# Scratch tensors laid out in 64 adjacent rows, the rotated query stored once and split in the attention, and fp32 logits for the compressed branch

## The chip, the cores and the metric

The kernel runs on one NeuronCore of one Trainium2 chip. The metric is device time in microseconds (us) of one execution, lower is better. TensorE is called PE here, VectorE DVE, ScalarE ACT, GpSimd POOL, and SyncE SP; the last issues most of the DMAs.

## The reference, cut to what matters

```python
xn = layernorm(x)                                   # x [2, 1024, 256]
q = apply_rope((xn @ W_q).reshape(B, T, 32, 64))    # 32 query heads
k = apply_rope((xn @ W_k).reshape(B, T, 8, 64));  v = (xn @ W_v).reshape(B, T, 8, 64)
kc = repeat(k.reshape(B, 8, 16, 64 * 64) @ W_ck, 4);  vc = repeat(v.reshape(...) @ W_cv, 4)
out_c = softmax(q @ kc.T * scale) @ vc              # 16 compressed blocks
out_s = softmax(q @ k.T * scale) @ v                # all 1024 keys
out_w = softmax(where(window of 64, q @ k.T * scale, -inf)) @ v
g = softmax(xn @ W_gate)
s = (g_c * out_c + g_s * out_s + g_w * out_w) @ W_o
return x + s * silu(ffn(xn))                        # ffn: 4-bit weights, gelu gate
```

Every batch has 1024 tokens and every group of four query heads shares one key and value head.

## The kernel before, in words

Everything is float32. Where precision is wanted from the fast matmul format (`F32R`), a value is split in a high part (a copy rounded to that format) and a low part (the value minus the high part), and three products stand for one: high by high, low by high, high by low. The function `three` lists them. All scratch tensors in DRAM (`q_scr`, `k_scr`, `c_scr`, `r_scr`, `vc_scr`, `o_scr`) are written by one stage and read by a later one. The stages follow each other, each a block with a program for every engine; a stage begins when all engines have ended the one before, and each waits for its stores.

**Dense stages.** `norm_and_weights` normalises x and unpacks the feed-forward weights, `mlp_phase` computes the gate `g_t`, `kv_phase` computes keys and values. Rotation works on even and odd elements apart (`e` = 0 or 1): the projection gives two PSUM tiles, DVE multiplies each with cosine and sine (`tu`), POOL adds the two (`ab`), ACT copies the sum to the high part and DVE subtracts for the low part, and both go to `k_scr[n, b, part, e, row, t]`.

**compress_phase.** SP loads all keys in 16 DMAs (L656, L657) to `kx`, whose 128 partitions hold part and element (`l`, `e`, `i`). PE first computes the compressed values from `v_all` and `wide` (L670), then, when `wc` is split and all of `kx` is there, the compressed keys in 128 matmuls (L679). DVE copies them to `kc_all` as high parts (L712) and low parts (L716).

**query_phase.** 32 steps `j`, for eight groups `g`, two batches `b` and two halves of the tokens. Each engine runs a software pipeline over the steps, with the later parts of step j some steps behind its projection (lags L_SPLIT 1 to L_OUT 6). PE projects (L855: 12 matmuls of 512 columns), DVE rotates (L1044), POOL sums (`q_ab`, L954), ACT splits off `qh` (L1000), POOL `ql` (L931), and SP stores both to `q_scr[g, b, part, e, row, t]` (L802). For the compressed branch PE multiplies `kcb`, the block diagonal form of the compressed keys, with `qh` and `ql` (L870), ACT copies the result (`lc`, L995), PE transposes it (L883), DVE and ACT do the softmax over 16 blocks (L1052, L1056, L1004, L1023 to L1031), PE transposes the probabilities (L892), ACT copies them (`pc`, L1010), and PE multiplies with `vcb`, the block diagonal compressed values, in two matmuls that use one PSUM bank in turn (L837). ACT copies each (L976) and SP stores it to `c_scr` (L818). POOL copies `kcb` for each batch and group (L946), and SP loads `vcb` (L811), each in four pieces. On SP, one step issues the store of `qh`, that of `ql`, the `vcb` loads of every other step, and the stores to `c_scr`, in this order, and each waits for its data.

**attention_phase.** 512 units `u`, each 128 queries of one head against 1024 keys. Eight units are one stage `y` of the loads: one pair of heads and one half of the tokens. PE works in rows of two units: `score` for u and u+1 (L1217: 12 matmuls, each pair on rows 0 to 63 and 64 to 127 of the array), `turn` (L1225: transposes of the probabilities of a unit ten back), `values` (L1241), and `turn` of the next unit. DVE takes the maximum (L1314) and the window (L1317), ACT the exponential (L1272), POOL shifts and mixes the window part (`shift`, `mix`: L1374, L1385 to L1396) once every four units (a quarter `q`). ACT and DVE copy the transposed probabilities (L1280, L1338); PE can't transpose the next half before such a copy (`t_free`). The reciprocals of the sums (`r_q`) are turned on DVE once a stage (L1333), stored to `r_scr`, and read back broadcast over 64 partitions each (`r_sb`, L1172); with them DVE scales the result of a stage (`scale`, L1345), POOL adds the compressed part (`final`, L1401), and SP stores it (`o_scr`).

The order on SP for stage y is written out:

```python
if y + 2 < NB:
    sp.wait_ge(s_ready, 8 * (y + 1))
    load_qa(y + 2)
    if y % 4 == 3 and y // 4 + 2 < 2 * HKV:
        load_k(y // 4 + 2)
...
if 1 <= y < NB + 1:
    store_r(y - 1)
    load_c(y - 1)
    load_r(y - 1)
if y >= 2:
    store_o(y - 2)
```

`load_qa` issues eight DMAs of 128 KB, `load_k` four. Each has a source of 2 x 32 rows of 2 KB (`e`, `i`) and a destination of 64 partitions.

**out_phase** multiplies with W_o, gates, transposes and adds x.

## Time and profile before

| | us |
|---|---|
| median of 3 runs (lowest, highest) | 3126.4 (3125.43, 3129.82) |
| the profiled execution: time | 3122.5 |
| its span, first to last instruction | 3120.4 |
| PE, DVE, ACT, POOL busy | 2370.3, 1801.9, 1411.3, 1013.1 |
| query stage, from 587.2 to 1076.3 | 489.1 |
| attention, first score to last, 1110.9 to 2979.9 | 1869.0 |

Busy time is the time in which an engine had an instruction in work; PE's ends are modelled, so PE busy is not PE at its peak. The mean clock granted to PE was 0.864 of its full rate, which stands for a mix of its two levels, 1.2 and 2.4 GHz.

### The profile page before, as it was taken

Reading aid. Unit: us, or ns where it says so; the run is one execution under the profiler, and the core shown is the slowest. Engines: PE = TensorE matmul, PEld = TensorE weight load, DVE = VectorE, ACT = ScalarE, POOL = GpSimd, SP = SyncE. Lnnn points to the kernel's source line nnn. Section 1 sums busy time; section 2 is a strip of 40 time slices with the busy share of each in tenths; the row PEclk is TensorE's granted clock in tenths of the full one; section 3 lists DMA queues with packets and bytes.
Section 4 is the critical chain, followed back from the end, with each engine's and each line's share of the span. In section 5 each row is a group of like instructions: output and inputs, shape, how many; then the busy total and the mean of one; then the engine's idle time right before and its main releaser. Section 6 shows DMA issues by size and latency. Waiting matters only on the chain. (4 is left out here: it accounts for less than half of the span.)

```text
span 3120.4 us, 40129 instructions
## 1 busy us (share of the span) xinstructions
PE 2370.3 (76%) x14497; PEld 1658.8 (53%) x14497; DVE 1801.9 (58%) x2714; ACT 1411.3 (45%) x2471; POOL 1013.1 (32%) x1378
## 2 busy tenths in 40 slices
PE   4999982766667448778778778778779778778889
PEld 4777761533334125555556556456556455556567
DVE  9776640244444146666657657567667566666645
ACT  1343330122222235556546556456556456556653
POOL 0000030333333024434434444334434344344420
PEclk7899996678777569889889889889889889889999
DMA  2000063122232211211121221211211211212246
GB/s 84 1 1 1 0 177 119 73 104 102 101 117 106 83 51 63 71 68 67 67 70 65 71 71 63 70 66 68 71 67 68 70 67 68 70 64 70 72 130 194
DMA packets 140009, 234.90 MB, mean 75 GB/s; under 512 B 28336, under 2 KB 36912, under 8 KB 139312
## 3 DMA queue, kind: packets, MB, share of 16 engines
q1 hardware_dynamic: 139824, 232.47, 21.6%
q8 instruction: 112, 1.84, 0.2%
q14 instruction: 73, 0.60, 0.1%
HBM read 153.72 MB, written 78.71 MB: 74 GB/s over the span
## 5 line engine op out<-in xcount | busy, mean ns | idle before, releaser
L1225 PE MATMUL ps<-ident_sb,prob 128*128 128x128 f32 x4096 | 609.1, 292 | 356.5 <-ACT pt L1280 356.5
L1225 PEld LDWEIGHTS ps<-ident_sb,prob 128*128 128x128 f32 x4096 | 464.8, 147 | 573.0 <-ACT pt L1280 369.1
L1272 ACT ACTIVATE prob<-ps,nmax 128x1024 f32<-128x1024 f32 x512 | 571.2, 1116 | 428.5 <-DVE wl L1317 428.3
L1314 DVE TENSOR_REDUCE nmax<-ps 128x1 f32<-128x1024 f32 x512 | 623.9, 1219 | 134.4 <-PE ps L1217 128.7
L1280 ACT ACTIVATE pt<-ps 128x512 f32<-128x512 f32 x768 | 460.5, 600 | 358.9 <-PE ps L1225 358.5
L1241 PE MATMUL ps<-pt,v_all 128*64 128x256 f32 x4096 | 500.8, 387 | 0.9 <-DVE pt L1338 0.9
L1217 PE MATMUL ps<-k_hi,qa 64*128 64x512 f32 x2048 | 431.9, 459 | 60.2 <-DMA qa<-q_scr 52.7
L1374 POOL TENSOR_TENSOR wl<-wl,nmax_w 128x768 f32<-128x768 f32 x128 | 187.7, 1466 | 606.6 <-DVE nmax_w L1355 606.6
L1241 PEld LDWEIGHTS ps<-pt,v_all 128*64 128x64 f32 x4096 | 273.0, 137 | 158.5 <-issue 47.1
L1217 PEld LDWEIGHTS ps<-k_hi,qa 64*128 64x128 f32 x2048 | 215.3, 206 | 154.0 <-DMA qa<-q_scr 55.3
L1338 DVE COPY pt<-ps 128x512 f32<-128x512 f32 x256 | 177.1, 692 | 205.0 <-PE ps L1225 205.0
L1396 POOL TENSOR_TENSOR prob<-prob,wl 128x192 f32<-128x192 f32 (+1 forms) x512 | 278.3, 575 | 10.0
L1345 DVE TENSOR_TENSOR o_t<-ps,r_sb 128x512 f32<-128x512 f32 x64 | 44.3, 692 | 380.9 <-DMA r_sb<-r_scr 377.0
L1217 PE MATMUL ps<-k_lo,qa 64*128 64x512 f32 x1024 | 223.4, 431 | 0.0
L837 PE MATMUL ps<-pc,vcb 64*128 64x512 f32 x128 | 95.0, 830 | 156.5 <-DMA vcb<-vc_scr 100.9
L1391 POOL TENSOR_TENSOR wl<-wl,ratio 128x768 f32<-128x768 f32 x128 | 187.8, 1467 | 0.0
L1385 POOL TENSOR_TENSOR ratio<-sums,recs 128x4 f32<-128x4 f32 x128 | 25.4, 199 | 478.3 <-DVE recs L1325 478.3
L1044 DVE TENSOR_TENSOR q_tu<-ps,rot_q_sb 128x1024 f32<-128x1024 f32 x64 | 75.4, 1219 | 179.9 <-PE ps L855 179.9
L976 ACT ACTIVATE c_st<-ps 128x512 f32<-128x512 f32 x64 | 38.2, 597 | 293.7 <-PE ps L837 212.0
L1317 DVE TENSOR_TENSOR wl<-ps,mask_a_sb 128x192 f32<-128x192 f32 (+1 forms) x512 | 170.5, 333 | 0.0
L954 POOL TENSOR_TENSOR q_ab<-q_tu 128x1024 f32<-128x1024 f32 x32 | 75.7, 2365 | 226.4 <-DVE q_tu L1044 163.6
L1298 ACT ACTIVATE wl<-wl 128x768 f32<-128x768 f32 x128 | 108.2, 845 | 65.6 <-POOL wl L1374 65.6
(163 smaller groups left out, 3390.1 us busy)
## 6 DMA issues: line engine op xcount, KB each, us to landing
qa<-q_scr SPq DMA_DIRECT2D x512, 128.0 KB
q_scr<-qh SPq DMA_DIRECT2D x32, 512.0 KB, 2.8
q_scr<-ql SPq DMA_DIRECT2D x32, 512.0 KB, 2.8
c_scr<-c_st SPq DMA_DIRECT2D x64, 256.0 KB, 2.3
c_sb<-c_scr SPq DMA_DIRECT2D x64, 256.0 KB, 9.9
r_sb<-r_scr SPq DMA_DIRECT2D x128, 128.0 KB, 2.9
o_scr<-o_t SPq DMA_DIRECT2D x64, 256.0 KB, 3.0
o<-o_scr SPq DMA_DIRECT2D x64, 256.0 KB, 3.0
```

Source lines behind the costliest of these rows:

```text
L1217: ins = pe.matmul(ps[:, 2 * (u % 2) + half, :], lhs, k_part[rows, b, :], start=(k < 2), stop=(k >= 4))
L1225: ins = pe.transpose(ps[:, 4 + half, (cc % 4) * P:(cc % 4 + 1) * P], prob[:, v % NU, cc * P:(cc + 1) * P], ident[:])
L1241: ins = pe.matmul(ps[D * h:D * h + D, 6 + y % 2, (q % 2) * 2 * P:(q % 2 + 1) * 2 * P], v_all[:, TJ * b + cc, D * g:D * g + D], pt[:, q % 2 ...
L1272: act.activation(prob[:, u % NU], ps[:, s0:s0 + 2, :].rearrange("p a n -> p (a n)"), ACT.Exp, bias=nmax[:, u % NU:u % NU + 1], accum_out=s ...
L1280: act.activation(pt_view(v, half), t_view(half), ACT.Copy).then_inc(t_free[half], 1)
L1298: act.activation(wl[:, q % 4], wl[:, q % 4], ACT.Exp).then_inc(w_exp, 1)
L1314: dve.tensor_reduce(nmax[:, u % NU:u % NU + 1], src, X, ALU.max, negate=True).then_inc(max_done, 1)
L1317: dve.tensor_tensor(dst[:, lo:WW], src[:, P * j - WIN + lo:P * j + P], mask_a[:, lo:WW], ALU.add)\
L1338: dve.tensor_copy(pt_view(v, 1), t_view(1)).then_inc(t_free[1], 1)
L1374: pool.tensor_tensor(w4, w4, nmax_w[:, q % 4].unsqueeze(2).broadcast_to([P, 4, WW]), ALU.add).then_inc(w_shift, 1)
L1391: ch.link(pool.tensor_tensor(w4, w4, ratio[:, q % 4].unsqueeze(2).broadcast_to([P, 4, WW]), ALU.mult))
L1396: pool.tensor_tensor(dst, dst, w4[:, n, lo:WW], ALU.add).then_inc(comb, 1)
```

## The change

`k_scr` and `q_scr` are laid out with the row before `e`, so that the 64 rows (i, e) of a head are adjacent, and every load names them as one dimension of 64. The `kx` loads become 32 of 64 partitions each; W_ck is loaded in one DMA with its rows in their own order. Compressed keys stay fp32: `kc_all` and `kcb` hold no low part, and `kcb` and `vcb` are built once, for all groups, at the start of the query stage. The query stage stores the rotated sum `ab` itself, once per step. The logits of the compressed branch come from `ab` as stationary operand, in eight fp32 matmuls per step straight in the transposed form, so `lc` and its transposes go; probabilities are written twice side by side, their transposes give `pc` on 128 partitions, and the two `compressed` matmuls take rows 0 to 63 and 64 to 127 and a PSUM bank each. ACT issues the stores to `c_scr`, SP keeps those of the sums. The loops are written out instead of running as loops in hardware. In the attention `load_q` brings the sums to `qf` in four DMAs a stage, ACT makes the high part (`q_high`, once in eight units, after the copies) and POOL the low part (`q_low`, after `shift`). In SP's program for a stage the sums come first, then the reciprocals, and the key loads with their wait for the scores after these.

```diff
-    q_scr = dram("q_scr", [HKV, B, 2, 2, P, T], F32)
-    k_scr = dram("k_scr", [2, B, 2, 2, P, T], F32)
+    q_scr = dram("q_scr", [HKV, B, P, 2, T], F32)
+    k_scr = dram("k_scr", [2, B, 2, P, 2, T], F32)
...
-                        src = k_scr[g // 4, b, :, :, 32 * (g % 4):32 * (g % 4) + 32, :].rearrange("l e i t -> (l e) i t")
-                        sp.dma_start(f32(kx[:, 2 * g + b, :]), src).then_inc(x_in, 16)
+                        for part in range(2):
+                            src = k_scr[g // 4, b, part, 32 * (g % 4):32 * (g % 4) + 32].rearrange("i e t -> (i e) t")
+                            sp.dma_start(f32(kx[D * part:D * part + D, 2 * g + b, :]), src).then_inc(x_in, 16)
...
-                        dve.tensor_copy(kc_all[32 * h:32 * h + 32, e, 0, :], ps[32 * e:32 * e + 32, 7, 0:NK]).then_inc(kc_hi, 1)
-                for e in range(2):
-                    for h in range(4):
-                        dve.wait_ge(kc_hi, 4 * e + h + 1)
-                        dve.tensor_tensor(kc_all[32 * h:32 * h + 32, e, 1, :], ps[32 * e:32 * e + 32, 7, 0:NK],
-                                          f32(kc_all[32 * h:32 * h + 32, e, 0, :]), ALU.subtract).then_inc(kc_lo, 1)
+                        dve.tensor_copy(kc_all[32 * h:32 * h + 32, e, :], ps[32 * e:32 * e + 32, 7, 0:NK])
...
+            L_LT, L_PROB, L_PT, L_C, L_OUT, L_STORE = 2, 3, 4, 5, 6, 7
...
+                sp.wait_ge(zeroed, 1)
+                vc = vc_scr.rearrange("m p d -> (m p) d").rearrange("(g n) d -> n g d", n=NBLK)
+                for h in range(REP):
+                    r = D * (h // 2) + NBLK * h
+                    sp.dma_start(vcb[r:r + NBLK, :, D * (h % 2):D * (h % 2) + D], vc).then_inc(vcb_in, 16)
+                for j in range(NJ):
+                    g, b, half = place(j)
+                    sp.wait_ge(q_sum, j + 1)
+                    sp.dma_start(q_scr[g, b, :, :, half * CH:(half + 1) * CH], ab[:, j % 4]).then_inc(q_stored[j % 4], 16)
...
+                def logits(j):
+                    g, b, half = place(j)
+                    pe.wait_ge(q_sum, j + 1)
+                    if j == 0:
+                        pe.wait_ge(kcb_ready, REP)
+                    if j >= 1:
+                        pe.wait_ge(c_shift, j)
+                    for t in range(4):
+                        for e in range(2):
+                            ins = pe.matmul(ps[:, 4, t * D:(t + 1) * D], ab[:, j % 4, e, t * P:(t + 1) * P], kcb[:, B * g + b, e, :],
+                                            start=(e == 0), stop=(e == 1))
+                    ins.then_inc(lt_ready, 1)
...
+                def compressed(j):
...
+                    for hp in range(2):
+                        rows = slice(D * hp, D * hp + D)
+                        ins = pe.matmul(ps[:, 6 + hp, :], vcb[rows, B * g + b, :], pc[rows, j % 2, :], start=True, stop=True)
+                    ins.then_inc(cc_ready, 1)
+
+                for s in range(NJ + L_C):
+                    if live(s):
+                        project(s)
+                    if live(s - L_LT):
+                        logits(s - L_LT)
+                    if live(s - L_PT):
+                        turn(s - L_PT)
+                    if live(s - L_C):
+                        compressed(s - L_C)
...
+                        for n in range(2):
+                            dve.tensor_tensor(prob_c[:, j % 2, :, n * D:(n + 1) * D].rearrange("p t (h n) -> p t h n", h=REP),
+                                              blocks(), per_head(1).unsqueeze(3).broadcast_to([P, 4, REP, NBLK]),
+                                              ALU.mult).then_inc(c_prob, 1)
...
-                def load_qa(y):
+                def load_q(y):
                     g, b, pair = stage(8 * y)
                     hf = y % 2
+                    if y >= 2:
+                        sp.wait_ge(q_lo, y - 1)
                     for h in range(2):
                         r = 32 * (2 * pair + h)
-                        for part in range(2):
-                            src = q_scr[g, b, part, :, r:r + 32, hf * CH:(hf + 1) * CH]
-                            for half in range(2):
-                                sp.dma_start(f32(qa[D * half:D * half + D, hf, h, part]), src).then_inc(qa_in[hf], 16)
+                        src = q_scr[g, b, r:r + 32, :, hf * CH:(hf + 1) * CH].rearrange("i e t -> (i e) t")
+                        for half in range(2):
+                            sp.dma_start(qf[D * half:D * half + D, hf, h], src).then_inc(qf_in[hf], 16)
...
+                load_q(0)
                 load_k(0)
-                load_qa(0)
                 sp.dma_start(mask_a[:], a["mask_a"]).then_inc(const_in, 16)
-                load_qa(1)
+                load_q(1)
                 load_k(1)
                 for y in range(NB + 2):
                     if y + 2 < NB:
-                        sp.wait_ge(s_ready, 8 * (y + 1))
-                        load_qa(y + 2)
-                        if y % 4 == 3 and y // 4 + 2 < 2 * HKV:
-                            load_k(y // 4 + 2)
...
+                        load_q(y + 2)
                     if 1 <= y < NB + 1:
                         store_r(y - 1)
                         load_c(y - 1)
                         load_r(y - 1)
+                    if y < NB and y % 4 == 3 and y // 4 + 2 < 2 * HKV:
+                        sp.wait_ge(s_ready, 8 * (y + 1))
+                        load_k(y // 4 + 2)
...
+                def q_high(y):
+                    act.wait_ge(qf_in[y % 2], 64 * (y // 2 + 1))
+                    need(act, s_ready, 8 * (y - 1))
+                    act.activation(qa[:, y % 2, 0], qf[:, y % 2], ACT.Copy).then_inc(q_hi, 1)
...
+                    if u % 8 == 0 and live(u + 8):
+                        q_high(u // 8 + 1)
...
+                def q_low(y):
+                    pool.wait_ge(q_hi, y + 1)
+                    pool.tensor_tensor(qa[:, y % 2, 1], qf[:, y % 2], f32(qa[:, y % 2, 0]), ALU.subtract).then_inc(q_lo, 1)
...
                     shift(q)
+                    if q % 2 == 0 and q // 2 + 1 < NB:
+                        q_low(q // 2 + 1)
```

## Rows read from the trace of the kernel before

**Rows 1.** The page, part 1: busy us (share of the span) and instructions.

```profile
PE 2370.3 (76%) x14497; PEld 1658.8 (53%) x14497; DVE 1801.9 (58%) x2714; ACT 1411.3 (45%) x2471; POOL 1013.1 (32%) x1378
```

**Rows 2.** Table by stage: stretch, length, busy time of each engine, clock, DMA share, GB/s.

```profile
453.57:542.82 89.25, 28.63 (x129) 26.43 (x129) 4.63 (x4) 8.15 (x7) 0.00 (x0) 0.68 0.33 114
542.82:587.20 44.38, 36.90 (x128) 27.07 (x128) 6.66 (x16) 0.00 (x0) 0.00 (x0) 0.50 0.02 9
587.20:1076.30 489.10, 315.73 (x960) 180.21 (x960) 190.49 (x256) 120.37 (x209) 179.76 (x149) 0.76 0.28 108
1076.30:1110.88 34.58, 0.00 (x0) 0.00 (x1) 0.00 (x0) 0.00 (x0) 0.10 (x1) 0.50 0.14 49
1110.88:2979.90 1869.02, 1492.13 (x11040) 1021.17 (x11040) 1205.93 (x1840) 1066.76 (x1897) 790.85 (x1200) 0.90 0.19 67
...
3015.70:3120.40 104.70, 93.39 (x416) 76.90 (x416) 57.42 (x76) 44.22 (x68) 0.00 (x0) 0.94 0.63 201
```

**Rows 3.** What L1345 waits for, and the longest wait of SP's queue.

```profile
  DMA r_sb<-r_scr: 377.0, 61
...
SPq L1172 <- DMA r_scr<-r_t: 417.0, 64, 8.7
```

**Rows 4.** SP's queue in order of time, one stage of the attention.

```profile
1869.53 13.19 SPq L1149 DMA_DIRECT2D qa<-q_scr  x8
...
1894.57 1.14 SPq L1172 DMA_DIRECT2D r_sb<-r_scr  x2
...
1896.38 13.30 SPq L1149 DMA_DIRECT2D qa<-q_scr  x8
```

**Rows 5.** Stretches with `qa` loads, with `kx` loads, and in `kv_phase`; columns as in rows 2.

```profile
1876.00:1880.00 4.00, 4.00 (x23) 2.91 (x22) 2.49 (x6) 2.09 (x5) 2.70 (x2) 0.65 0.13 50
...
490.00:500.00 10.00, 0.00 (x0) 0.00 (x0) 0.00 (x0) 0.00 (x0) 0.00 (x0) 0.50 0.26 104
...
395.00:400.00 5.00, 4.76 (x11) 3.79 (x12) 0.19 (x1) 0.00 (x0) 5.00 (x1) 0.50 0.87 367
```

**Rows 6.** Groups of the query stage: shapes, count, busy us, mean ns, idle before.

```profile
L837 PE MATMUL ps<-pc,vcb 64*128 64x512 f32 x128 | 95.0, 830 | 156.5 <-DMA vcb<-vc_scr 100.9 <-ACT c_st L976 30.0 <-ACT pc L1010 24.1
...
L1044 DVE TENSOR_TENSOR q_tu<-ps,rot_q_sb 128x1024 f32<-128x1024 f32 x64 | 75.4, 1219 | 179.9 <-PE ps L855 179.9
L931 POOL TENSOR_TENSOR ql<-q_ab,qh 128x1024 fp32r<-128x1024 f32 x32 | 75.2, 2349 | 37.3 <-ACT qh L1000 37.3
...
L1000 ACT ACTIVATE qh<-q_ab 128x1024 fp32r<-128x1024 f32 x32 | 33.4, 1044 | 13.3 <-POOL q_ab L954 13.3
```

**Rows 7.** Order of time in `compress_phase`: start, us, instructions.

```profile
453.57 66.50 SPq L657 DMA_DIRECT2D kx<-k_scr  x16
...
483.28 4.63 DVE L705 TENSOR_TENSOR wc<-wc_raw,wc 128x1024 fp32r<-128x1024 f32 x4 [37.86 <-ACT wc L694]
...
583.37 3.55 DVE L716 TENSOR_TENSOR kc_all<-ps,kc_all 32x256 fp32r<-32x256 f32 x8
```

**Rows 8.** fp32 passes with 128x128 weights: L670 in order of time; a stretch of L320 (3 columns).

```profile
453.62 28.30 PE L670 MATMUL ps<-v_all,wc_wide 128*128 128x128 f32 x128 [0.94 <-PEq L483]
...
56.00:62.00 6.00, 6.00 (x30) 6.00 (x29) 5.93 (x6) 0.00 (x0) 0.00 (x0) 0.50 0.13 12
```

**Rows 9.** Attention without a stall: two rows of PE as a stretch, then PE, ACT, POOL.

```profile
1818.29:1829.34 11.05, 11.05 (x90) 7.64 (x89) 9.29 (x14) 8.37 (x17) 5.38 (x9) 1.00 0.14 51
...
1818.29 0.50 PE L1217 MATMUL ps<-k_hi,qa 64*128 64x512 f32 x2
...
1819.89 1.09 PE L1225 MATMUL ps<-ident_sb,prob 128*128 128x128 f32 x8
...
1820.64 0.60 ACT L1280 ACTIVATE pt<-ps 128x512 f32<-128x512 f32 x1 [1.83 <-PE ps L1225]
...
1829.03 0.20 POOL L1385 TENSOR_TENSOR ratio<-sums,recs 128x4 f32<-128x4 f32 x1 [4.31 <-DVE recs L1325]
```

**Rows 10.** One `compressed` matmul, two passes, at full clock, order of time.

```profile
852.83 1.12 PE L837 MATMUL ps<-pc,vcb 64*128 64x512 f32 x2
```

More of the change, by code:

```diff
@@ L821, in _ @@
                 for n in range(4):
-                    sp.wait_ge(q_stored[n], 2 * 16 * (NJ // 4))
-                for hp in range(2):
-                    sp.wait_ge(cc_stored[hp], 16 * NJ)
+                    sp.wait_ge(q_stored[n], 16 * (NJ // 4))
             @blk.tensor
             def _(pe):
-                def compressed(it, k, hp):
-                    j, m, g, b, half, past = place(it, k, L_OUT)
-                    if half == 0 and hp == 0:
-                        pe.wait_ge(vcb_in[b], 64 * (g + 1))
-                    pe.wait_ge(pc_out, j + 1)
-                    if hp == 1:
-                        pe.wait_ge(cc_out[0], j + 1)
-                    elif past(1):
-                        pe.wait_ge(cc_out[1], j)
-                    pe.matmul(ps[:, 7, :], vcb[0:D, b, hp, :], pc[:, m % 2], start=True, stop=True).then_inc(cc_ready[hp], 1)
@@ L894, in _, with project @@
-                steps(pe, step)
-            def w_view(g, kt):
-                return raw[:, kt, bass.ds(g * REP * D, REP * D)].rearrange("p (h i e) -> p e h i", h=REP, e=2)
-            def splits(it, k, on):
-                return on(0) and k % 4 == 2 and not (isinstance(it, int) and it == NJ // 8 - 1 and k == 6)
-            def buffer_free(eng, j, m, n4, past):
-                if past(4):
-                    eng.wait_ge(q_stored[m % 4], 32 * n4)
-                    eng.wait_ge(lc_ready, j - 3)
+                def project(j):
+                    g, b, half = place(j)
+                    if j % 4 == 0:
+                        pe.wait_ge(wql_done, g + 1)
+                    if j >= 2:
+                        pe.wait_ge(q_rot, j - 1)
+                    cols = slice(b * T + half * CH, b * T + (half + 1) * CH)
+                    for e in range(2):
+                        n = 0
+                        for kt in range(KT):
+                            for w, x in three(kt, wq[0][:, g % 2, kt, e, :], wq[1][:, g % 2, kt, e, :],
+                                              xh[:, kt, cols], xl[:, kt, cols]):
+                                ins = pe.matmul(ps[:, 2 * (j % 2) + e, :], w, x, start=(n == 0), stop=(n == 5))
+                                n += 1
+                    ins.then_inc(q_ready, 1)
@@ L1015, in _, with per_head, blocks @@
                 ch = Chain(dve, c_chain)
-                def step(it, k, on):
-                    if on(L_PROB):
-                        j, m, g, b, half, past = place(it, k, L_PROB)
+                dve.wait_ge(q_in, 16)
+                def per_head(n):
+                    return mc[:, n, :].rearrange("p (t h) -> p t h", t=4)
+                def blocks():
+                    return ec[:].rearrange("p (t h) n -> p t h n", t=4)
+                for s in range(NJ + L_PROB):
+                    if live(s - L_PROB):
+                        j = s - L_PROB
+                        g, b, half = place(j)
                         dve.wait_ge(c_exp, j + 1)
```

340 lines of the change are left out of this document (113 added, 227 removed).

## The prediction

> **What bounds the kernel now.** I read the busy time first, then one table by stage, then inside each stage the waits and the order of time. No engine is full: PE, the busiest, works for 76% of the span [rows 1], so the stages must be read one by one. The table by stage [rows 2] shows where PE stands idle: 89 us around the load of `kx`, 489 us of query stage with PE busy for 316, 35 us with nothing at all, and 1869 us of attention with PE busy for 1492.
>
> In the attention the reader should start from VectorE. Before L1345 it waits for `r_sb` 61 times, 377 us in all, and the queue on SP spends 417 us at L1172 waiting for the store of `r_t` [rows 3]. The queue in order of time shows why [rows 4]: the eight loads of `qa` occupy it from 1869.53 to 1882.7, only then is the small store issued, and its landing is seen at 1894.57, after 11.7 us. The two `r_sb` loads follow, then the eight loads of the next stage. From 1869.53 to 1896.38 that is a closed ring of 26.8 us, and in it the queue waits for no computing engine. So the attention is bound by its loads, not by PE. They are slow because they use little of the DMA: a stretch of `qa` loads has a busy share of 0.13 at 50 GB/s, two sixteenths; the `kx` loads have 0.26 at 104 GB/s, four sixteenths; a stretch with wide loads reached 0.87 and 367 GB/s [rows 5]. Two and four are the sizes of the outermost dimension of those two sources (e; part and e).
>
> In the query stage PE has no long stretch without a hole. It waits 101 us for `vcb` loads [rows 6], which stand in SP's program behind the waits for `qh` and `ql`.
>
> **The change, part by part.** All sums are against the profiled execution (span 3120.4, 2.1 us around it).
>
> *kx (L656).* 8.39 MB, now as 32 loads of 64 rows of 4 KB. At 367 GB/s they take 23 us, at half that 46; with 2 to 3 us for landing they are in between 479 and 502, from 453.57. PE also needs `wc`, ready at 483.28 + 4.63 = 487.9 [rows 7]. I take 488.0 for the first L679 matmul instead of 542.85: -54.8 (bounds -41 and -55). Its 128 passes, 36.9 us, ran at 0.50 clock although PE was busy throughout [rows 2]. PE will have been idle for 5 us before it, so I leave it; at the full clock it would be -18, the low end.
>
> *kc_all.* Eight subtractions go, 3.55 us on the path, as the eight casts before them [rows 7]: -3.6.
>
> *Query stage, 489.1 us.* Per step one store of sums remains, the split (L1000, 1.04 us; L931, 2.35 us, [rows 6]), the copy of `lc` and its four transposes go, the `vcb` loads become four at the start. PE's own step is then: 12 projection matmuls at 0.23 = 2.8 (the output stage, nearly all of the same form, has 416 in 93.39 us, 0.224 each [rows 2]); 8 fp32 logit matmuls; 4 transposes, 0.6; two `compressed` matmuls, now in separate row halves and banks: one took 1.12 for its two passes [rows 10], so 1.1 if they run side by side, 2.1 if not (L1217's halves do: 12 matmuls of 512 columns in 1.6 us [rows 9]). An fp32 matmul is recorded as two passes, so the logits are 16 passes with 128x128 weights and 64 columns. Such passes took 28.30 / 128 = 0.221 with 128 columns, and 0.207 with 3 columns at half clock (29 weight loads in 6.00 us), which would be 0.104 at full [rows 8]. 64 columns lie between: 0.18, so 2.9 (1.7 to 3.5). Four waits add about 0.3 each. Sum: 8.5 us at full clock. At half: 5.1 + 3.5 + 1.0 + 2.1 + 1.0 = 12.7. VectorE needs two L1044 (2.4 [rows 6]), three small passes of 0.42, L1026 (0.2 to 1.5), the reciprocal and two L1031: 6.7 at most, so PE sets the pace; GpSimd has 2.4 and ScalarE under 3. The stage now has a mean clock of 0.76 [rows 2], about half its time at each level, which would give 10.1; with fewer holes I expect about 0.9, which gives 9.1. I take 9.6 (7.9 to 12.7). From the first projection to the last: 31 x 9.6 = 298. Before it GpSimd clears a larger `vcb`, then `wql`: 3.6 in place of 4.0. After it the chain of the last step: projection 2.8, two logits 6, shift, exp and normalisation 4.6, turn, copies and `compressed` 4, store 3, handovers and waits 7: 28, where 67 are spent now. Stage: 330, so -159.5 (bounds -63 to -213).
>
> *Start of the attention, 34.6 us.* Now four `q` loads stand first: 2.2 to issue, 2.9 to land (what a 128 KB `r_sb` load took), then split on ScalarE 1.0 and GpSimd 2.35; `k` lands meanwhile: 9 us. -25.6.
>
> *Attention, 1869.0 us.* Loads of `q` are half the bytes; at wide speed 512 KB take under 3 us per stage, not 21. The order in the queue also changes: `load_q` waits only for `q_lo`, long past, so the store of `r_t` is issued when turned (row 8y+2), five rows of about 5.5 us before L1345 wants it, for a chain of about 8 us. The 377 us of waiting go. What is late next is PE: where no stall falls, two rows, from the score group at 1818.29 to the next but one, take 11.05 us, with PE busy throughout at clock 1.00 [rows 9]: 5.52 a row. One stage is four such rows, 22.1; with 0.3 for L1345 between two peaks, 22.4. The new work hides: the 1.04 on ScalarE stands after the copies of a row with no window exp, where ScalarE now idles 1.82; the 2.35 on GpSimd stands after `shift` of an even quarter, where it idles 4.31 [rows 9]. Without that cover each would cost PE at most its own length, 64 x 3.4 = 217 us together. 64 x 22.4 = 1434: -435 (22.1 to 24.5 per stage: -455 to -301).
>
> Tail, output stage, MLP and keys stay. Sum: -54.8 - 3.6 - 159.5 - 25.6 - 435.0 = -678.5. 3120.4 - 678.5 + 2.1 = 2444; the median of the runs lies 3.9 over the profiled execution (3126.4 to 3122.5), so 2448.
>
> The Trainium skill, TensorE: Matmul & The Clock Gate, section LDWEIGHTS, gives a weight load as columns / 1.2 in ns, 107 for 128 columns. By it the logits are 1.7 us at full clock and 31 steps are 37 us shorter; the 0.207 at half clock agrees if it halves, the 0.221 at full clock does not, and the sum stays between them.
>
> **Rivals.**
> 1. *A new wait in the attention* (0.15). The splits disturb the in-order queues: ScalarE's copies release PE's transposes, and GpSimd's `mix` feeds them. For: ScalarE and GpSimd are coupled to PE in every row. Against: both holes are larger than the work. Full price 217: 2665; half of it, 2556.
> 2. *The query stage stays slow* (0.17). Logits are light work; the clock stayed at 0.50 through L679's 128 thin passes while PE was busy [rows 2]. All steps at 12.7: +96, 2544. Against: the projections at 0.23 are in every step.
> 3. *The loads don't spread* (0.04): 64 adjacent rows still run on two engines. `kx` at 50 GB/s needs 168 us: +133; the start +14; the attention keeps its gain, since 10.5 us of `q` fit in 22. 2595. No plain 64-row load is in the trace. The Trainium skill, DMA: Bandwidth & Descriptors, section on why a DMA increments its semaphore by 16, says the number of engines is the largest up to 16 that divides the slowest dimension of both sides; the shares of two and four sixteenths agree, and it would give 16 here, hence the small chance.
> 4. *Slower than before* (0.01): the clock is at half through the whole attention. A row then takes up to 11.0 us, 256 rows 2826: +1390, 3838. It decides from 5.6 + 678 / 256 = 8.2 us a row. Against it: 0.90 on average with all the stalls [rows 2], and 1.00 in the stretch without one [rows 9].
> 5. *Better than my sum* (0.08): L679 at full clock and steps of 7.9: 2377.
>
> **How the numbers follow.** The likeliest case, 0.55, has its own range 2395 to 2510. Rivals 2 and 5 and half of rival 1 and 3 lie within 2370 to 2600; what is left out is about 0.15. A measurement of this kernel tells apart about 0.2%, 6 us; only rival 4 is on that side. Faster 0.98, same 0.01, slower 0.01.
>
> **What would show it.** DMA share above 0.6 during `kx`, L679 starting near 488; L1345 not waiting for `r_sb`; score groups 5.5 to 5.7 apart at clock 1.00 and 22 to 23 us a stage; a query step near 9.6, PE busy over 85% of it. The prediction is wrong if L1225 waits for ScalarE or GpSimd once a stage, or if logit passes take over 0.22 us.

## The result and the profile after

The changed kernel takes 2304.8 us (median of 4 runs, 2300.7 to 2306.8) beside 3127.9 of the kernel before on the same chip: ratio 0.7367, 95% interval 0.7354 to 0.7380. The forecast was 2448 with a range from 2370 to 2600. The direction was right, but the gain is 137 us larger than forecast in the profiled executions, and the time lies 65 us under the low end.

The busy time of each engine over the whole span of the changed kernel, to be read beside [rows 1]:

```profile
PE 2160.4 (94%) x14689; PEld 1579.8 (69%) x14689; DVE 1768.1 (77%) x2738; ACT 1415.7 (61%) x2471; POOL 1078.0 (47%) x1348
```

PE has gone from 76% to 94% of a shorter span. The same table by stage as [rows 2]: `kx` load, `kc` matmuls, query stage, start of the attention, attention, output stage:

```profile
457.56:497.90 40.34, 28.63 (x129) 26.45 (x130) 4.63 (x4) 8.16 (x7) 0.00 (x0) 0.90 1.00 230
497.90:538.50 40.60, 36.90 (x128) 27.05 (x128) 3.33 (x8) 0.00 (x0) 0.00 (x0) 0.50 0.08 33
538.50:752.70 214.20, 201.96 (x1152) 154.21 (x1152) 166.62 (x288) 66.95 (x145) 94.86 (x54) 0.97 0.45 169
752.70:760.80 8.10, 0.00 (x0) 0.00 (x0) 0.00 (x0) 1.06 (x1) 2.46 (x2) 0.50 0.56 168
760.80:2163.90 1403.10, 1391.41 (x11040) 964.49 (x11040) 1200.16 (x1841) 1123.39 (x1960) 938.60 (x1263) 0.99 0.21 66
2199.60:2304.70 105.10, 93.93 (x416) 77.14 (x416) 57.29 (x76) 44.16 (x68) 0.00 (x0) 0.94 0.64 200
```

Against [rows 2], each stage's own length before minus after gives the account:

| part | forecast | measured | missed by |
|---|---|---|---|
| stages ahead of `kx` | 0 | +4.0 | +4.0 |
| `kx` (89.3 to 40.3) | -54.8 | -48.9 | +5.9 |
| `kc` and its copies (44.4 to 40.6) | -3.6 | -3.8 | -0.2 |
| query stage (489.1 to 214.2) | -159.5 | -274.9 | -115.4 |
| start of the attention (34.6 to 8.1) | -25.6 | -26.5 | -0.9 |
| attention (1869.0 to 1403.1) | -435.0 | -465.9 | -30.9 |
| rest | 0 | +0.3 | +0.3 |
| sum | -678.5 | -815.7 | -137.2 |

So five sixths of the miss are one term, the query stage. One of its steps in order of time (start, us, instructions), from its first projection matmul to the first of the next step:

```profile
640.14 0.50 PE L792 MATMUL ps<-xh,wqh 128*128 128x512 f32 x1
...
642.79 0.39 PE L792 MATMUL ps<-xl,wqh 128*128 128x512 f32 x1
643.01 1.89 PE L806 MATMUL ps<-kcb,q_ab 128*128 128x64 f32 x16
644.74 0.60 PE L816 MATMUL ps<-ident_sb,prob_c 128*128 128x128 f32 x4
645.28 1.13 PE L829 MATMUL ps<-pc,vcb 64*128 64x512 f32 x4
646.34 0.50 PE L792 MATMUL ps<-xh,wqh 128*128 128x512 f32 x1
```

From one start to the next, the 16 logit passes take 1.73 us, 0.108 each; the transposes 0.54; the two `compressed` matmuls, four passes, 1.06 together, so they do run side by side ([rows 10] had one alone in 1.12); the next projection follows without a hole. The step is 6.20 us long, with 2.87 of projections. The first projections of the first and of the last step start at 541.78 and 726.94, so over the stage a step takes 185.16 / 31 = 5.97 us on average; the first steps lack the parts that follow with a lag. (The 6.04 in the expectations below was taken with a later matmul of the last step; it is 0.07 too long.) The same stretch, with the granted clock of 0.98 behind the busy times:

```profile
541.78:726.94 185.16, 184.19 (x1049) 142.62 (x1049) 154.86 (x260) 52.54 (x116) 87.56 (x50) 0.98 0.43 163
```

What PE waits for, from the query stage to the end of the attention (us in total, times, longest):

```profile
PE ps L1127 <- POOL qa L1323: 13.2, 1, 13.2
PE ps L1127 <- ACT prob L1182: 9.3, 7, 2.3
PE ps L792 <- POOL wql L855: 7.2, 2, 7.0
PE ps L1135 <- ACT pt L1190: 2.4, 4, 0.9
PE ps L829 <- ACT c_st L898: 2.3, 3, 1.3
```

Those are 34 us in 1630, and the two largest single ones are the two starts. No wait for `r_sb` or `vcb` is left.

### The profile page after: what moved, and what is told of

It reads as the page before. It is cut to its first block and busy times, and to the rows that moved or that the text cites. A ratio compares the mean times of both kernels' runs of the same rounds, so it can differ in the third digit from the quotient of the medians.

```text
span 2304.7 us, 39560 instructions
## 1 busy us (share of the span) xinstructions
PE 2160.4 (94%) x14689; PEld 1579.8 (69%) x14689; DVE 1768.1 (77%) x2738; ACT 1415.7 (61%) x2471; POOL 1078.0 (47%) x1348
## 5 line engine op out<-in xcount | busy, mean ns | idle before, releaser
L1135 PEld LDWEIGHTS ps<-ident_sb,prob 128*128 128x128 f32 x4096 | 438.9, 141 | 195.0 <-issue 156.0
L1135 PE MATMUL ps<-ident_sb,prob 128*128 128x128 f32 x4096 | 560.7, 280 | 4.5 <-ACT pt L1190 4.5
L1127 PE MATMUL ps<-k_hi,qa 64*128 64x512 f32 x2048 | 395.8, 422 | 22.5 <-POOL qa L1323 13.2
L1127 PEld LDWEIGHTS ps<-k_hi,qa 64*128 64x128 f32 x2048 | 195.1, 186 | 104.1 <-issue 43.9
L1127 PE MATMUL ps<-k_lo,qa 64*128 64x512 f32 x1024 | 204.0, 393 | 0.0
L589 POOL MEMSET wc_wide<- 128x8192 f32 x1 | 6.9, 6926 | 396.8 <-POOLq L368 396.8
L1323 POOL TENSOR_TENSOR qa<-qf,qa 128x1024 fp32r<-128x1024 f32 x64 | 152.1, 2376 | 5.6 <-ACT qa L1195 5.6
L422 ACT ACTIVATE v_all<-ps 128x512 f32<-128x512 f32 x64 | 38.3, 598 | 175.3 <-PE ps L397 175.3
L1273 DVE TENSOR_REDUCE nmax_w<-wl 128x4 f32<-128x768 f32 x128 | 122.0, 953 | 4.4
```

Of the source, the lines that this page charges most:

```text
L1127: ins = pe.matmul(ps[:, 2 * (u % 2) + half, :], lhs, k_part[rows, b, :], start=(k < 2), stop=(k >= 4))
L1135: ins = pe.transpose(ps[:, 4 + half, (cc % 4) * P:(cc % 4 + 1) * P], prob[:, v % NU, cc * P:(cc + 1) * P], ident[:])
L1323: pool.tensor_tensor(qa[:, y % 2, 1], qf[:, y % 2], f32(qa[:, y % 2, 0]), ALU.subtract).then_inc(q_lo, 1)
```

## The experiments

**Which part freed the attention.** The layout, the place of the sums in the queue and the halved bytes were changed together. The first experiment is the kernel before with the layout alone (`k_scr` and the load of W_ck are changed in the same way):

```
-    q_scr = dram("q_scr", [HKV, B, 2, 2, P, T], F32)
+    q_scr = dram("q_scr", [HKV, B, 2, P, 2, T], F32)
-                            src = k_scr[g // 4, b, part, :, 32 * (g % 4):32 * (g % 4) + 32, cols]
+                            src = k_scr[g // 4, b, part, 32 * (g % 4):32 * (g % 4) + 32, :, cols].rearrange("i e t -> (i e) t")
-                            src = q_scr[g, b, part, :, r:r + 32, hf * CH:(hf + 1) * CH]
+                            src = q_scr[g, b, part, r:r + 32, :, hf * CH:(hf + 1) * CH].rearrange("i e t -> (i e) t")
```

> The kernel before, with only the layout of the scratch changed, so that all loads of k and q are of 64 adjacent rows; q still split in the query stage and stored twice, eight q loads a stage, the old order in SP's queue. If the two and four sixteenths were the cause of the attention's ring (theory A), eight q loads now take some 5 us instead of 13, the store and the two loads of sums some 6 more, the ring is done about when PE has done its work, and the attention falls from 1869 us to between 1403 and 1500; kx gives 49, the start of the attention some 20, the query stage stays at 489. Total 2590 to 2690 us. If the place of the sums in the queue was the cause (theory B), the attention stays over 1700 and the total over 2900 us.

Measured: 2601.1 us (2598.0 to 2601.5), ratio 0.8323 (0.8305 to 0.8341). Its attention, and what PE still waits for in its query stage:

```profile
1056.30:2460.00 1403.70, 1393.68 (x11040) 966.15 (x11040) 1200.24 (x1841) 1063.57 (x1897) 791.39 (x1200) 0.99 0.30 89
```

```profile
PE ps L836 <- DMA vcb<-vc_scr: 98.1, 14, 7.6
PE ps L836 <- ACT c_st L975: 35.9, 19, 4.9
PE ps L836 <- ACT pc L1009: 24.2, 17, 1.6
```

1403.7 us against 1403.1 of the changed kernel: the layout alone gives the whole gain of the attention, with eight loads a stage and the old order. Theory A holds. Of the gain of 823 us, 521 (3122.4 to 2601.1 on this chip) are the layout's; the rest is in the query stage, whose waits stand here as they were. That stage was 504.2 us long in this run (542.2 to 1046.4), 15 us more than before, though the expectation had it at 489; why is not shown.

The next two undo one part each in the changed kernel. First the old order:

```
+                        sp.wait_ge(s_ready, 8 * (y + 1))
                         load_q(y + 2)
+                        if y % 4 == 3 and y // 4 + 2 < 2 * HKV:
+                            load_k(y // 4 + 2)
...
                     if 1 <= y < NB + 1:
                         store_r(y - 1)
```

> The changed kernel with the queue order of before in the attention (wait for the stage's scores, then q and k loads, then the sums). Theory A: loads are short enough that the order hardly matters: 2305 to 2330 us, waits for the sums under 30 us in all. Theory B: the order gave the gain: 2400 us or more, with waits of VectorE for r_sb back in every stage.

Measured: 2304.4 us (2299.3 to 2306.1): no difference. In SP's queue the four loads of a stage now occupy 2.4 us, and the sums go out right behind them:

```profile
816.68 2.36 SPq L1059 DMA_DIRECT2D qf<-q_scr  x4
819.09 0.57 SPq L1070 DMA_DIRECT2D r_scr<-r_t  x1
819.70 0.47 SPq L1074 DMA_DIRECT2D c_sb<-c_scr  x1
821.26 1.10 SPq L1082 DMA_DIRECT2D r_sb<-r_scr  x2
```

From the first load to the end of the `r_sb` issues are 5.7 us; in [rows 4], with eight narrow loads, the same took 26.2. Then the narrow loads with the new order:

```
-    q_scr = dram("q_scr", [HKV, B, P, 2, T], F32)
+    q_scr = dram("q_scr", [HKV, B, 2, P, T], F32)
-                        src = q_scr[g, b, r:r + 32, :, hf * CH:(hf + 1) * CH].rearrange("i e t -> (i e) t")
+                        src = q_scr[g, b, :, r:r + 32, hf * CH:(hf + 1) * CH]
```

> The changed kernel with q stored and loaded as before in its layout (outermost dimension of two), new queue order. Rows of q meet other rows of k here, so the scores are not the reference's; every instruction stays. Theory A in its strict form (each load must be wide): four loads of 10 us or more in all put the sums behind them again, 2400 us or more. Theory B (the order gave the gain): the loads hide in a stage of 22 us, 2305 to 2320 us. If both e2 and this one stay at 2305, either part alone would have done.

Measured: 2317.1 us (2313.8 to 2322.0), some 12 more. In the profiled execution, the longest of the four, the first scores wait 22.6 us instead of 13.2, and from the first score to the last are 1409.6 us instead of 1402.9:

```profile
PE ps L1127 <- POOL qa L1323: 22.6, 1, 22.6
PE ps L1127 <- ACT prob L1182: 11.0, 5, 4.7
```

Theory A in its strict form falls. So either remedy would have been nearly enough in the attention: wide loads with the old order, or half the bytes in narrow loads of `q` with the new order. Together they do not add up. Whether the order or the halved bytes does it in the second case was not separated.

**Does the split hide?** Both its halves done twice over:

```
+                    act.wait_ge(q_one, y + 1)
+                    act.activation(qa[:, y % 2, 0], qf[:, y % 2], ACT.Copy).then_inc(q_hi, 1)
...
+                    pool.wait_ge(q_two, y + 1)
+                    pool.tensor_tensor(qa[:, y % 2, 1], qf[:, y % 2], f32(qa[:, y % 2, 0]), ALU.subtract).then_inc(q_lo, 1)
```

> The changed kernel with both halves of the split in the attention done twice over, one after the other (1.04 us more on ScalarE, 2.35 more on GpSimd, per stage of 22 us). If they hide in the idle time of both engines (theory A): 2305 to 2312 us. If they lengthen the row in which they stand (my first rival): up to 64 x 3.4 = 217 us more, 2350 us or above.

Measured: 2308.4 us (2306.4 to 2311.1). Its attention as a stretch:

```profile
760.80:2163.90 1403.10, 1390.53 (x11034) 963.95 (x11032) 1199.53 (x1840) 1183.09 (x2023) 1085.14 (x1326) 0.99 0.21 65
```

GpSimd has 147 us and ScalarE 60 us more than in the same stretch of the changed kernel. From the first score to the last are 1404.5 us instead of 1402.9, and the first scores wait 16.5 us instead of 13.2, since the doubled split stands before them once. My first rival falls: 217 us of more work cost under 5 us.

**The price of a logit pass.** The moving side of the logits was cut to 32 columns and widened to 128:

```
-  ... ps[:, 4, t * D:(t + 1) * D], ..., kcb[:, B * g + b, e, :]
+  ... ps[:, 4, t * D:t * D + 32],  ..., kcb[:, B * g + b, e, 0:32]
or
+  ... ps[:, 4, t * P:(t + 1) * P], ..., kcb[:, B * g + b].rearrange("p e d -> p (e d)")
```

> The changed kernel with the moving side of the compressed logits cut from 64 to 32 columns (half of the logits are left out). A pass took 0.108 us with 64 columns. If a pass costs by its columns (theory E), it now takes 0.054 us and a query step is 0.87 us shorter: 2277 us. If its floor is the load of the 128 weight columns (theory F), it stays at 0.107 and the time at 2305 us.

> The changed kernel with the moving side of the logits widened from 64 to 128 columns (what VectorE reads behind them is no longer the logits of its block). Theories E and F both give 0.213 us a pass (the 0.221 of the value compression at full clock), a step of 7.7 us in place of 6.04, and 2359 us if TensorE sets the pace. If something else set the pace of the step, the time stays below 2330 us.

Measured: 2305.7 us (2301.6 to 2307.4) and 2303.9 us (2302.1 to 2308.6). The logits and the transposes behind them, with 32 columns:

```profile
640.14 1.86 PE L806 MATMUL ps<-kcb,q_ab 128*128 128x32 f32 x16
641.84 0.63 PE L816 MATMUL ps<-ident_sb,prob_c 128*128 128x128 f32 x4
```

and with 128:

```profile
640.95 1.95 PE L806 MATMUL ps<-kcb,q_ab 128*128 128x128 f32 x16
642.73 0.60 PE L816 MATMUL ps<-ident_sb,prob_c 128*128 128x128 f32 x4
```

A pass costs 0.106, 0.108 and 0.111 us with 32, 64 and 128 moving columns, nearly nothing for the columns. Theory F holds for the small side; for 128 columns both theories failed, and the expectation of 2359 us with them. The slow passes of [rows 8], 0.221 with 128 columns, must then have another cause. Their moving side is read at a stride: `v_all[:, :, :, d]`, one element out of 64, with the tokens innermost, so that one column lies 512 elements or 2 KB behind the other. `kx` is read with 64 elements or 256 bytes between the columns; the expectation below takes 256 bytes for both.

**The stride.** Both compressions with their moving side contiguous:

```
-                    xs = v_all[:].rearrange("p t (g d) -> p g t d", d=D)[:, :, :, d]
+                    xs = v_all[:].rearrange("p t f -> p (t f)")[:, P * d:P * d + P]
-                    xs = kx[:].rearrange("p g (n s) -> p (g n) s", s=BS)[:, :, s]
+                    xs = kx[:].rearrange("p g t -> p (g t)")[:, NK * s:NK * s + NK]
```

> The changed kernel with the moving side of both compressions read contiguously instead of at strides of 256 bytes (what the compressions sum is then other elements, so both their results differ). If the stride is what made a pass of 128 columns cost 0.221 us in the value compression against 0.111 in the widened logits (theory K), its 128 passes fall from 28.3 to about 14.2 us; this hides behind the kx load in part, which lands at 40 us anyhow. In the key compression a matmul of 256 columns took 0.288 us at the half clock; contiguous it takes 0.213 at the half clock (27 us, 2295 us in all) or, if the slow feed was what held the clock down, 0.107 at the full one (14 us, 2282 us). If the stride costs nothing (theory L), both stay, 2305 us.

Measured: 2282.5 us (2281.9 to 2285.7), ratio 0.7322 (0.7309 to 0.7336). The two groups in the changed kernel (shapes, count, busy us, mean ns, idle before):

```profile
L676 PE MATMUL ps<-kx,wc 128*64 128x256 f32 x128 | 36.9, 475 | 11.3 <-DMA kx<-k_scr 11.3
L667 PE MATMUL ps<-v_all,wc_wide 128*128 128x128 f32 x128 | 28.3, 397 | 0.9 <-PEq L483 0.9
```

and here the same two groups:

```profile
L676 PE MATMUL ps<-kx,wc 128*64 128x256 f32 x128 | 16.0, 290 | 24.8 <-DMA kx<-k_scr 24.8
L667 PE MATMUL ps<-v_all,wc_wide 128*128 128x128 f32 x128 | 14.5, 276 | 0.9 <-PEq L483 0.9
```

The beginning and the rest of L676 as stretches (columns as in [rows 2]):

```profile
493.87:496.00 2.13, 2.13 (x10) 2.13 (x11) 0.00 (x0) 0.00 (x0) 0.00 (x0) 0.50 1.01 423
496.50:509.00 12.50, 12.50 (x112) 12.50 (x111) 0.00 (x0) 0.00 (x0) 0.00 (x0) 1.00 0.05 15
```

Theory K holds. A value pass falls from 0.221 to 0.113 us (14.5 / 128), which is about what the widened logits cost. A key matmul falls from 0.288 to 0.125 us on average: 0.21 while the granted clock is 0.50, and 0.11 from 496.5 us on, where it is 1.00 instead of 0.50, although PE had stood idle for 24.8 us just before the first of them. The Trainium skill, SBUF — State Buffer, section Door 1: The DMA port swizzle, says that each access that crosses into a new 16-byte line pays a penalty, so that four fp32 elements are as far as one can stride for free; the strides here are 2 KB and 256 bytes, and the trace agrees: the value passes take 0.221 us strided and 0.113 contiguous. No run here tries other lengths of stride.

**The clock of the key compression** was also tried from two other sides. PE kept busy ahead of it:

```
+                for n in range(50):
+                    pe.matmul(ps[:, 5, :], xh[:, 0, 0:P], xh[:, 0, 0:CH], start=True, stop=True)
                 pe.wait_ge(wcl_done, 1)
```

> The changed kernel with 50 full-size fp32r matmuls of 512 columns, whose result nobody uses, on TensorE between the transpose of vct and the wait for kx, so that TensorE is not idle before the 128 thin matmuls of kc. If the idle time before them is what lowers the clock (theory C), they run at 1.00 and take 18.5 instead of 36.9 us: 2287 us. If it is the thin matmuls themselves (theory D), they stay at or fall to 0.50 and the time is 2305 to 2312 us.

Measured: 2303.7 us (2301.7 to 2304.9), no difference. PE is busy at the full clock up to the matmuls, and they fall to the half level all the same:

```profile
486.00:498.00 12.00, 12.00 (x51) 8.82 (x50) 2.57 (x3) 1.22 (x3) 0.00 (x0) 1.00 1.01 295
498.00:535.00 37.00, 33.46 (x117) 24.20 (x115) 3.33 (x8) 0.00 (x0) 0.00 (x0) 0.52 0.01 2
```

Theory C falls: idle time before them is not the cause. The run shows one thing more, because the clock fell only after some of the strided matmuls were done. L678 alone at either level:

```profile
494.55:499.30 4.75, 4.69 (x17) 2.73 (x18) 1.00 0.75 304
499.60:531.00 31.40, 31.40 (x112) 23.26 (x110) 0.50 0.00 1
```

In both stretches one starts 0.29 us after the other. A strided key matmul costs the same at the full clock and at half of it, so the 18 us that the prediction and the expectation above put on the clock were never there: the price is that of the strided reading. And half as many of them, each with twice the stationary columns:

```
-                    for n in range(2):
-                        ins = pe.matmul(ps[0:D, 7, 0:NK], wc[:, n, s, :], xs, start=(s == 0 and n == 0),
-                                        stop=(s == BS - 1 and n == 1))
+                    ins = pe.matmul(ps[:, 7, 0:NK], wc[:, s].rearrange("p n d -> p (n d)"), xs, start=(s == 0), stop=(s == BS - 1))
```

> The changed kernel with the high and low part of the key-compression weights side by side in one stationary tile of 128 columns, so 64 matmuls of 256 columns in place of 128, whose two halves VectorE adds (one copy more). If a matmul keeps its 0.288 us and the clock its half level, 18.4 us go: 2287 us. If it was the narrow stationary tile of 64 columns that held the clock down (theory D narrowed), the clock is 1.00, a matmul takes 0.11 to 0.15 us and 27 us or more go: 2276 us.

Measured: 2286.2 us (2283.0 to 2288.9), and in a later measurement beside the changed kernel:

> The changed kernel once more, as the measure for the two beside it on this chip: 2300 to 2307 us.

> e9_kc_wide once more beside the changed kernel: 64 matmuls in place of 128 at the same half clock, 18 us less than the run beside it.

2304.5 us (2299.0 to 2307.4) and 2284.9 us (2282.2 to 2286.8), ratios 0.7374 (0.7363 to 0.7385) and 0.7314 (0.7304 to 0.7324) to the kernel before. The matmuls as a group in the first of its profiles:

```profile
L677 PE MATMUL ps<-kx,wc 128*128 128x256 f32 x64 | 18.6, 476 | 11.3 <-DMA kx<-k_scr 11.3
```

and a stretch in which they run:

```profile
498.00:520.00 22.00, 14.97 (x53) 14.54 (x51) 3.76 (x9) 2.69 (x5) 2.84 (x3) 0.50 0.10 26
```

A strided matmul costs 0.29 us with 64 stationary columns or with 128; the clock stays at 0.50. So of idle time ahead, narrow weights and strided reading, only the last made a difference to the clock of these matmuls (0.50 is its level of 1.2 GHz, 1.00 that of 2.4). It is not a rule for strided reading as such: the value passes are strided too, and the two stretches from 465 to 480 us that are shown further down, with value passes alone, have a clock of 1.00. What sets the two apart (the format, 256 columns against 128, 256 bytes against 2 KB) was not tried, so why the key matmuls run at the half clock stays open. This kernel is 19.6 us faster than the changed one, by half the number of matmuls.

**What the holes cost in the query stage.** The split was put back there, first once and then four times over:

```
+                        act.activation(qh[:, (s - 1) % 2], ab[:, (s - 1) % 4], ACT.Copy).then_inc(qh_done, 1)
...
+                        dve.tensor_tensor(ql[:, (s - 1) % 2], ab[:, (s - 1) % 4], f32(qh[:, (s - 1) % 2]), ALU.subtract).then_inc(ql_done, 1)
```

> The changed kernel with the split of the rotated query back in the query stage (rounding on ScalarE, 1.0 us, subtraction on VectorE, 2.35 us, per step), beside the one in the attention; its halves are not stored. VectorE was busy for 5.3 of 6.0 us of a step. If work counts only by engine (theory G), VectorE now has 7.6 us, the step takes 7.6 to 8.0 and the whole 2353 to 2365 us, with TensorE idle a fifth of the stage; what its granted clock does there shows whether holes of 1.5 us lower it. If the split hides (theory H), 2305 to 2312 us.

Measured: 2333.1 us (2331.2 to 2336.2), 28 more. The price of 2.35 us in that expectation was GpSimd's; on VectorE the subtraction takes 1.21, so that VectorE has 90.6 us in 100 and a step is 6.7 us. A stretch of 15 steps:

```profile
600.00:700.00 100.00, 96.39 (x541) 70.18 (x540) 90.60 (x148) 44.95 (x83) 54.41 (x24) 1.00 0.41 158
```

and the subtraction as a group in it:

```profile
L967 DVE TENSOR_TENSOR ql<-q_ab,qh 128x1024 fp32r<-128x1024 f32 x15 | 18.2, 1214 | 0.0
```

Theory G holds with that price: VectorE is the next engine behind PE, and the split could not have stayed on it for nothing. PE waits for it in one step of three or four, for about 1 us:

```profile
647.53 1.97 PE L810 MATMUL ps<-kcb,q_ab 128*128 128x64 f32 x16 [1.08 <-DVE ec L976]
```

In this stretch such holes leave the clock at 1.00.

The second of the two repeats it:

```
-                        dve.tensor_tensor(ql[:, (s - 1) % 2], ...).then_inc(ql_done, 1)
+                        for n in range(4):
+                            if n:
+                                dve.wait_ge(ql_step, 3 * (s - 1) + n)
+                            ins = dve.tensor_tensor(ql[:, (s - 1) % 2], ...)
+                            ins.then_inc(ql_done if n == 3 else ql_step, 1)
```

> As e7_split_back, with the subtraction on VectorE done four times per step, one after the other: 3 x 1.21 us more. VectorE's step is then about 6.65 + 3.65 = 10.3 us, TensorE is busy for 6.04 of it (59%), in holes of 4 us. If holes of this size bring the half clock (theory M), the granted clock of the stage falls well under 0.9 towards the 0.76 of before, TensorE's busy time per step rises towards 9, and the time stays at 2334 + 31 x 3.65 = 2447 us or somewhat more. If the clock stays at 1.00 (theory N), 2447 us with TensorE idle 40%.

Measured: 2505.0 us (2502.6 to 2511.4). The same stretch:

```profile
600.00:700.00 100.00, 70.44 (x290) 49.53 (x290) 93.93 (x105) 24.12 (x45) 33.03 (x12) 0.78 0.21 79
```

and two successive logit groups in order of time:

```profile
650.11 2.71 PE L811 MATMUL ps<-kcb,q_ab 128*128 128x64 f32 x16 [2.75 <-DVE ec L981]
...
663.17 2.17 PE L811 MATMUL ps<-kcb,q_ab 128*128 128x64 f32 x16 [3.45 <-DVE ec L981]
```

and the group over the whole stage:

```profile
L811 PE MATMUL ps<-kcb,q_ab 128*128 128x64 f32 x512 | 92.8, 358 | 124.1 <-DVE ec L981 124.1
```

The logit groups now start 12.4 us apart on average (563.72 to 923.07 for 29 steps), and after the first step most wait 2 to 6 us. With such holes the clock of the stretch is 0.78, near the 0.76 of [rows 2], and PE's work per step goes from 6.0 to about 0.70 x 12.4 = 8.7 us. Theory M holds. The time is 58 us above the expected 2447, because the repeated subtraction takes 1.76 us on average instead of 1.21.

Last, the loads of `vcb` late again, as four small ones per pair of steps behind the store of sums:

```
+                    for m in {NJ - 1: (NG - 2, NG - 1)}.get(j, (m,) if j >= 4 and j % 2 == 0 else ()):
+                        for h in range(REP):
+                            r = D * (h // 2) + NBLK * h
+                            sp.dma_start(vcb[r:r + NBLK, m, D * (h % 2):D * (h % 2) + D], vc[:, m]).then_inc(vcb_in[m % 4], 16)
```

> The changed kernel with the loads of vcb as before in their time: four small loads per pair of steps, each group issued behind the store of the step one ahead of its use, instead of four large ones at the start. In the kernel before, TensorE waited 100.9 us for them (14 waits of about 7 us). If that wait is a price of its own (theory I), it comes back, with less in front of it in SP's queue, at 2 to 4 us a pair: 2335 to 2370 us. If the stage hides it (theory J), 2305 to 2310 us.

Measured: 2322.8 us (2317.2 to 2325.2), ratio 0.7444 (0.7428 to 0.7459), some 18 more, about 1.1 per pair of steps. The step waits again:

```profile
PE ps L831 <- issue: 12.6, 14, 2.2
...
PE ps L831 <- DMA vcb<-vc_scr: 3.4, 1, 3.4
```

Neither theory's number was met: a late load costs, but a sixth of the 100.9 us of [rows 6], where two waits on the split stood ahead of it in the queue. Putting back the split (28 us) and the late loads (18 us) one at a time returns 46 of the 275 us that the query stage gained. The other parts of the change there (the logits without `lc` and its transposes, two banks for `compressed`, the stores to `c_scr` on ScalarE, the written-out loops) were not put back, so how the rest divides is not shown.

**Why `kx` was 6 us late.** Its loads ran with a DMA share of 1.00 and moved only 230 GB/s. Here, upon the wide key matmuls, both parts of a head are 128 adjacent rows:

```
-    k_scr = dram("k_scr", [2, B, 2, P, 2, T], F32)
+    k_scr = dram("k_scr", [HKV, B, 2, 32, 2, T], F32)
-                        for part in range(2):
-                            ...
+                        src = k_scr[g, b].rearrange("l i e t -> (l i e) t")
+                        sp.dma_start(f32(kx[:, 2 * g + b, :]), src).then_inc(x_in, 16)
```

> e9_kc_wide with the key scratch laid out so that both parts of a key head are 128 adjacent rows: 16 loads of kx to 128 partitions instead of 32 loads to 64; the stores of k become four times as many, of 32 partitions each. If the loads were slow because a destination of 64 partitions limits their rate (theory P), kx now moves at 330 GB/s or more and has landed before wc is ready at 488.3 us of the profile: the first kc matmul starts there instead of at 494.3, 6 us less than e9 beside it. If the limit is reading 8.39 MB while nothing else runs (theory Q), it stays at 494: no change. If the 64 stores are late, the keys' stage grows and the sum is slower than e9.

Measured: 2285.4 us (2283.5 to 2287.5), ratio 0.7316 (0.7306 to 0.7326), the same as the kernel beside it. The same stretch of the load in the one with 64 rows:

```profile
465.00:480.00 15.00, 15.00 (x70) 14.13 (x69) 0.00 (x0) 0.00 (x0) 0.00 (x0) 1.00 1.04 228
```

and in the one with 128:

```profile
465.00:480.00 15.00, 15.00 (x70) 14.10 (x69) 0.00 (x0) 0.00 (x0) 0.00 (x0) 1.00 1.02 409
```

In order of time, the first key matmul of the latter and its wait:

```profile
493.73 6.70 PE L677 MATMUL ps<-kx,wc 128*128 128x256 f32 x22 [5.35 <-DVE wc L702]
```

Theory P holds for the rate: 409 GB/s in place of 228 at the same share of busy engines, and the matmul waits for `wc` now, no longer for `kx`. (The size of one load doubled too, from 256 to 512 KB; the two were not separated.) The Trainium skill, SBUF — State Buffer, section Door 1: The DMA port swizzle, says that the partitions from 0 to 63 reach only 8 of SBUF's 16 ports, with some 218 GB/s at most; the 228 measured here is within 5% of that. The time stays: the first key matmul now comes 34.3 us after the first value pass instead of 40.7, but the compressions start at 459.4 instead of 453.8, and `wc` is ready 5.6 us later. Half of this is the end of the stores of `k`, four times as many: PE stands idle for 3.7 us before the compressions instead of 0.9. The rest may be theirs too or belong to the spread of that start from one execution to the next, given at the end; the run does not separate them.

## Why the prediction was wrong, step by step

**The bound of the attention: right.** It was bound by narrow loads with the sums behind them, and it is bound by PE now. Layout alone brings it to 1403.7 us. That the new place of the sums matters beside the wide loads is not so: the old order costs nothing. A stage takes 1403.1 / 64 = 21.9 us, not 22.4: a row is 5.48 us instead of the 5.52 of [rows 9], and the 0.3 that I added for L1345 was not there.

**`kx`: mechanism right, size 6 us off.** The loads spread over all engines. I took 367 GB/s from a stretch of [rows 5] whose loads were of another form; loads to 64 partitions give 228, those to 128 give 409. The bounds of 23 and 46 us held the 40.3, and I chose close to the wrong end. Its 36.9 us of matmuls at half clock stayed, but not because PE is idle before them, and the -18 that I held out for the full clock was wrong: strided, they cost 0.29 us at either level.

**The query stage: this is the step that failed.** Its forecast was 31 x 9.6 and a tail; measured are 31 x 5.97, 112 of the 115 us. That PE sets the pace was right. The terms that were mis-sized:
- *The pass price, 0.18 where 0.108 was measured: 16 x 0.072 x 31 = 36 us.* I set it between 0.221 and 0.104 because 64 columns lie between 3 and 128. The number of moving columns was not what set those rows apart; the stride was. The rule of the Trainium skill that I weighed there, TensorE: Matmul & The Clock Gate, section LDWEIGHTS (107 ns for 128 weight columns), agrees with the 0.106 to 0.111 us of the three widths, and the row that spoke against it measured something else.
- *Four waits of 0.3: 37 us.* PE has no hole between the parts of a step, since each part works on what other engines finished in an earlier step.
- *The clock at 0.9 and a margin of 0.5: 1.1 us a step, some 34 us.* The stage runs at 0.98 once it is under way. The mean of 0.76 before belonged to a stage with holes of several us in its steps (the run with four subtractions brings holes and low clock back together), and the same prediction took these holes away. I carried a part of the old clock over to a stage that no longer had its cause.

The three terms make 107 of the 112 us. My low bound of 7.9 lies even above the 7.3 that the low pass price alone gives (8.5 - 1.2), so it kept all the waits; without them it would have been 6.1. That is why the range missed too: each of its ends kept waits that were not there. Neither of the two signs that I named for a wrong prediction appeared; of the signs for a right one, the step near 9.6 and L679 starting near 488 failed.

**Rivals.** The first falls (the split done twice), the second falls (clock 0.97 on average), the third falls (share 1.00), the fourth falls (0.99 in the attention). The fifth, better than my sum, had the direction and neither its mechanism nor its price: L676 stayed at half clock and would have gained nothing from the full one, and the steps are 5.97, not 7.9; the time is 72 us under its 2377.

## What to carry to other kernels

When several parts of a step were separated by waits and the change removes them, let the clock correction and the handovers go as well and price the step once as bare PE work; that belongs in the range as its low end. Before a row is used as the price of another instruction, compare how its operands are read, not only their shapes: a strided moving side doubled a value pass (0.221 us against 0.113), and it set the price of a key matmul at 0.29 us whatever the clock. And a DMA's busy share of 1.00 is no proof that it moves what it can: look at its GB/s and its number of partitions.

## What was not expected of the hardware

- fp32 passes with 128 x 128 weights cost 0.106, 0.108 and 0.111 us for 32, 64 and 128 contiguous moving columns, and 0.221 with 128 columns at a stride of 2 KB.
- The 128 strided key matmuls ran at a granted clock of 0.50 though PE was busy throughout (36.9 us), and contiguous ones of the same number were at 1.00 from 2.6 us after their start, behind 24.8 us without work. The value passes, strided too, ran at 1.00.
- A strided key matmul cost 0.29 us at 1.00 and at 0.50.
- The same VectorE subtraction took 1.21 us once per step and 1.76 us on average when it stood four times in a row (1.21 to 3.32, with a median of 1.23). GpSimd's addition of the same size beside it took 3.23 us on average in both runs instead of 2.39. What they share was not tried.
- The 4.0 us ahead of `kx` are the spread from one execution to the next: in the profiled executions of kernels with the same code up to there, the `kx` loads were first issued between 450.7 and 457.6.
